# Expert tiles beside every item, gathers ahead of the layers, other PSUM banks, values laid out by ScalarE

### What does this kernel compute?

```python
x = L0_attn_x
xn = _layernorm(x)
x = x + _L0_attn_ref(xn, ...) + _L0_ffn_ref(xn, ...)   # causal linear attention; top-2 experts
xn = _layernorm(x)
x = x + _L1_attn_ref(xn, ...) + _L1_ffn_ref(xn, ...)   # linear attention; the net
return x

# _L0_attn_ref, per head (16 heads of 8):
q, k = elu(q * gate_norm) + 1, elu(k * gate_norm) + 1
kv_cumsum = jnp.cumsum(jnp.einsum('bhtd,bhtm->bhtdm', k, v), axis=2)
out = einsum('bhtd,bhtdm->bhtm', q, kv_cumsum) / (einsum('bhtd,bhtd->bht', q, cumsum(k)) + 1e-05)

# _L0_ffn_ref: y[e] = gelu(h[e] @ W1[e] + b1[e]) @ W2[e] + b2[e] + x, weighted by the two gates of the token
# _L1_ffn_ref, twice (8 heads of 64, window 64, bands of own and previous window):
h = shift_token(x); q, k, v = split(h @ wqkv); q, k = rotary_xpos(l2norm(q) * qs, l2norm(k) * ksc)
x = x + local_attention(q, k, v) @ wo
h = layernorm(shift_token(x)) * lg + lb; a, g = split(h @ w1 + b1)
x = x + (a * gelu(g)) @ w2 + b2
```

### What was edited?

An expert tile stands beside every item of the second pair instead of every other one; the tiles beside its projection and the first steps of the net are gone with that. The second pair's four gathers stand behind its items, ahead of the projection and of the net, instead of in steps 1 to 4 of the net, and its `combine`, norm and transpose follow two or three steps earlier. `gates` of the first pair stands behind `gating` and `elu`. The banks of the net's token shift, of its transposed norm and of its transposed state are others. ScalarE copies the values of layer 0 into `vext`, one instruction for each sequence, where GpSimd did it with four; GpSimd writes the ones beside them once, at its start.

```diff
@@ -195,7 +195,7 @@
                 put("l1_bias", b)
             if i == 4 * b + 10:
                 put("state_T", b, 0)
-        experts(i % 2 and i < ITEMS)
+        experts(i < ITEMS)
 
     first, second = range(U), range(U, B)
     for b in first:
@@ -221,10 +221,10 @@
         put("scatter", 0, c)
     for k in range(4, U * T):
         qkvg(k)
-    put("gates", 0)
     for name in ("gating", "elu"):
         for b in first:
             put(name, b)
+    put("gates", 0)
     for b in first:
         put("q_T", b)
         put("states", b)
@@ -251,10 +251,13 @@
         put("gates_T", b)
         experts(1)
     items(1, beside_second)
+    experts(SLOT_TILES + 2 - at[0])
+    for b in second:
+        put("gather", b, 0)
+        put("gather", b, 1)
     for name in ("att_T", "project0"):
         for b in second:
             put(name, b)
-            experts(1)
     put("layers", 0)
 
     beside = {}
@@ -271,13 +274,11 @@
     linear(0, 0, 2, "early")
     for b in second:
         u = b - U
-        for c in range(2):
-            at_step(2 * u + c + 1, "late", "gather", b, c)
-        at_step(2 * u + 3, "late", "combine", b)
-        at_step(2 * u + 3, "late", "norm1_stats", b)
-        at_step(2 * u + 4, "late", "norm1_power", b)
-        at_step(2 * u + 5, "early", "norm1", b)
-        at_step(2 * u + 5, "late", "state_T", b, 0)
+        at_step(u + 1, "late", "combine", b)
+        at_step(u + 1, "late", "norm1_stats", b)
+        at_step(u + 2, "late", "norm1_power", b)
+        at_step(u + 3, "early", "norm1", b)
+        at_step(u + 3, "late", "state_T", b, 0)
     for l in range(L):
         for p in range(PAIRS):
             for u in range(U):
@@ -529,7 +529,7 @@
         attT_done = sem("attT_done"); attT_ready = sem("attT_ready"); gT_done = sem("gT_done"); gT_ready = sem("gT_ready"); proj_done = sem("proj_done")
         x_base = sem("x_base")
 
-        zeros_set = sem("zeros_set"); zeros_stored = sem("zeros_stored"); chosen = sem("chosen"); counted = sem("counted")
+        zeros_set = sem("zeros_set"); ones_set = sem("ones_set"); zeros_stored = sem("zeros_stored"); chosen = sem("chosen"); counted = sem("counted")
         slots_ready = sem("slots_ready"); tile_experts_ready = sem("tile_experts_ready")
         scattered = [sem(f"scattered{p}") for p in range(PAIRS)]
 
@@ -647,12 +647,12 @@
         QK, SCORE, PB, OB = (0, 1), (2, 3), (4, 5), (6, 7)
         V_BANK, Q_BANK, K_BANK, OT_BANK, WO_BANK = 1, 4, 5, 0, 2
 
-        SHIFT_BANK, HNT_BANK, OUT_BANK, STATE_BANK = (3, 3), (6, 7), (6, 7), (3, 7)
+        SHIFT_BANK, HNT_BANK, OUT_BANK, STATE_BANK = (0, 0), (3, 3), (6, 7), (1, 3)
         HIDDEN_BANKS = ((0, 1), (6, 7), (4, 5))
 
         def state_bank(b, inst):
 
-            return XT_BANK if inst == 0 and b < U else STATE_BANK[b % U]
+            return STATE_BANK[b % U] if inst else XT_BANK if b < U else STATE_BANK[1]
 
 
         LQ, LK, LV, LKV, LNUM, LOT, LOUT = 6, 7, 3, 3, (6, 7), 3, 6
@@ -768,16 +768,10 @@
                     g.tensor_tensor(rstd[:, b, 0:k].rearrange("p k t -> p (k t)"), ve[:, b, 0:k].rearrange("p k t -> p (k t)"),
                                     mhalf[:, 0:k * T], ALU.pow).then_inc(rstd_ready[b], 1)
 
-                def ones_behind_v(b):
-
-                    u = b % U
-                    pool.wait_ge(qkvg_biased, T * (b + 1))
-                    v = a0["vext"][:, u].rearrange("p (t m h) -> p t m h", t=T, h=H0)
-                    g.memset(v[:, :, D0], 1.0)
-                    src = a0["qkvg"][:, u].rearrange("p (t c) -> p t c", t=T)[:, :, 256:384]
-                    for t in range(T):
-                        last = g.tensor_copy(v[:, t, 0:D0], src[:, t].rearrange("p (h m) -> p m h", h=H0))
-                    last.then_inc(v_ready, 1)
+                def ones_behind_v():
+                    for u in range(U):
+                        v = a0["vext"][:, u].rearrange("p (t m h) -> p t m h", t=T, h=H0)
+                        g.memset(v[:, :, D0], 1.0).then_inc(ones_set, 1)
 
                 def k_times_v(p, t, u):
 
@@ -838,6 +832,7 @@
                     g.tensor_tensor(qk, qk, bc(rn[:, b % 2], 2, D1), ALU.mult).then_inc(rotated, 1)
 
                 g.memset(zero_row, 0.0).then_inc(zeros_set, 1)
+                ones_behind_v()
                 pool.wait_ge(consts_loaded, N_CONSTS)
                 for name, i, *rest in plan["POOL"]:
                     if name == "norm_x":
@@ -846,9 +841,6 @@
                         scatter(i, *rest)
                     if name == "gather":
                         gather(i, *rest)
-                    if name == "gates":
-                        for u in range(U):
-                            ones_behind_v(i * U + u)
                     if name == "elu":
                         k_times_v(i // U, 0, i % U)
                     if name == "from_tile" and i % 4 == 0:
@@ -1006,6 +998,15 @@
                         act.wait_ge(qkvg_biased, T * (i + 1))
                         src = a0["qkvg"][:, i % U].rearrange("p (t c) -> p t c", t=T)[:, :, 384:512]
                         a.activation(a0["gn"][:, i % U].rearrange("p (t c) -> p t c", t=T), src, ACT.Tanh, scale=0.5).then_inc(gate_tanh, 1)
+                        if i < U:
+                            act.wait_ge(ones_set, U)
+                        else:
+
+                            act.wait_ge(kv_ready, U * T)
+                            act.wait_ge(state_done, U)
+                        a.activation(a0["vext"][:, i % U].rearrange("p (t m h) -> p t m h", t=T, h=H0)[:, :, 0:D0],
+                                     a0["qkvg"][:, i % U].rearrange("p (t c) -> p t c", t=T)[:, :, 256:384].rearrange(
+                                         "p t (h m) -> p t m h", h=H0), ACT.Copy).then_inc(v_ready, 1)
                     if name == "elu":
                         act.wait_ge(qk_min, i + 1)
                         a.activation(a0["me"][:, i % U], a0["me"][:, i % U], ACT.Exp).then_inc(qk_exp, 1)
```

### What does the profiler show before the change?

The page is one execution under the profiler, slowest core; times in us unless marked ns, Lnnn a source line. Parts: engine busy times, 40 slices in busy tenths (PEclk is TensorE's granted clock), DMA queues, the critical chain, the costliest instruction groups (busy, mean ns, idle before and its releaser), DMA issues. The chain is left out here.

```text
span 723.7 us, 13717 instructions
## 1 busy us (share of the span) xinstructions
PE 603.2 (83%) x5096; PEld 453.1 (63%) x5096; DVE 461.9 (64%) x928; ACT 375.8 (52%) x686; POOL 392.6 (54%) x268
## 2 busy tenths in 40 slices
PE   3548788998877988768898799998899988997877
PEld 3347678887755856456676557665566665575754
DVE  5745575371888036969887765888657877572333
ACT  3026755368424564636676466665638655545221
POOL 3584046014861039898997735888627877360000
PEclk9959999998989999989999999999999999999969
DMA  9934468575623400111101000110101010011001
GB/s 276 321 110 138 113 175 253 147 217 149 202 80 103 111 16 23 37 37 31 32 16 27 21 16 17 23 23 17 30 1 31 16 32 16 16 24 38 1 0 30
DMA packets 41148, 53.62 MB, mean 74 GB/s; under 512 B 5061, under 2 KB 29434, under 8 KB 41082
## 3 DMA queue, kind: packets, MB, share of 16 engines
q1 hardware_dynamic: 39034, 48.54, 24.5%
q0 software_dynamic: 2048, 4.20, 1.9%
HBM read 36.09 MB, written 9.18 MB: 63 GB/s over the span
## 5 line engine op out<-in xcount | busy, mean ns | idle before, releaser
L1503 PE MATMUL ps<-cst,arena 128*128 128x128 f32 x782 | 120.8, 287 | 57.6 <-POOL arena L838 12.8
L1503 PEld LDWEIGHTS ps<-cst,arena 128*128 128x128 f32 x782 | 91.7, 146 | 90.7 <-issue 46.9
L831 POOL TENSOR_TENSOR rn<-ssq,cst 128x16 f32<-128x16 f32 x32 | 94.9, 2964 | 63.0 <-DVE ssq L1345 62.3
L825 POOL TENSOR_TENSOR arena<-arena,tabs 128x512 f32<-128x512 f32 x64 | 95.2, 1508 | 9.9 <-ACT arena L928 9.9
L838 POOL TENSOR_TENSOR arena<-arena,rn 128x1024 f32<-128x1024 f32 x32 | 68.5, 2141 | 34.7 <-DVE arena L1336 31.9
L1327 DVE TENSOR_TENSOR arena<-arena,tabs 128x1024 f32<-128x1024 f32 x32 | 50.9, 1589 | 44.5 <-ACT arena L928 44.5
L1680 PE MATMUL ps<-wqkv,arena 128*128 128x512 f32 x128 | 66.6, 646 | 2.4 <-ACT arena L916 2.0
L791 POOL TENSOR_TENSOR arena<-arena 128x1152 f32<-128x1152 f32 x16 | 34.7, 2188 | 45.7 <-PE ps L1598 27.8
L998 ACT ACTIVATE arena<-ps,arena 128x128 f32<-128x128 f32 x184 | 52.3, 369 | 13.1 <-PE ps L1648 12.8
L928 ACT ACTIVATE arena<-ps 128x1024 f32<-128x1024 f32 x32 | 32.8, 1024 | 45.2 <-PE ps L1680 45.1
L1656 PE MATMUL ps<-arena 128*128 128x128 f32 x368 | 51.5, 285 | 2.8 <-ACT arena L1004 2.3
(11 more groups left out here) (190 smaller groups left out, 1297.4 us busy)
## 6 DMA issues: line engine op xcount, KB each, us to landing
arena<-in_pack SPq DMA_DIRECT2D x46, 515.0 KB, 3.9
arena<-arena SPq DMA_DIRECT2D x56, 130.0 KB, 2.3
slot_rows<-arena SPq DMA_DIRECT2D x2, 1472.0 KB, 11.5
arena<-slot_rows SPq DMA_DIRECT2D x46, 64.0 KB
out_rows<-arena SPq DMA_DIRECT2D x46, 64.0 KB
wqkv<-in_L_ffn_wqkv SPq DMA_DIRECT2D x1, 1536.0 KB
x<-in_x SPq DMA_DIRECT2D x4, 256.0 KB, 4.7
out<-x SPq DMA_DIRECT2D x4, 256.0 KB, 2.6
```

The costliest lines, as they stand in the source:

```text
L825: last = g.tensor_tensor(o[:, :, :, a:a + HD], q[:, :, :, c:c + HD], bc(tabs[:, l, 1, t, :, a:a + HD], 2, H1), ALU.mult)
L831: g.tensor_tensor(rn[:, b % 2], ssq[:, b % 2], mhalf, ALU.pow).then_inc(rn_ready, 1)
L1503: return nc.tensor.transpose(dst, src, ident)
```

### How fast was the old version?

| | before |
|---|---|
| time, median of 3 runs | 717.49 us (716.91 to 721.6) |
| the profiled execution's own time | 725.51 us |
| its span in the profile | 723.7 us |
| PE busy | 603.2 us (83%) |
| DVE busy | 461.9 us (64%) |
| POOL busy | 392.6 us (54%) |
| ACT busy | 375.8 us (52%) |

### Faster or slower?

New time over old: 0.9627, so faster.

The changed kernel takes 694.52 us (694.0 to 696.69, 4 runs) against 719.55 us for the kernel before (now the median of 4 runs), a ratio of 0.9627 with a 95% interval of 0.9576 to 0.9678: 25 us less. The profiled execution of before took 725.51 us, 6 us above its median, and that of after 694.0 us, so differences read off the two profiles add up to 31.5 us.

A forecast was written before the change was run, and what follows sets the result against it. GpSimd was taken to limit the net's first steps and PE the net later. Gains of 12 + 2 + 6 + 1 = 21 us, less 2, made 19 us and a forecast of 698.5 us, between 688 and 710.

The forecast's parts named there:

- 14 for the order: Second pair's new order: 12 us from gathers leaving the net's first steps, 2 us from items and projection.
- The banks, 6 of 19 us: Net's PE waits on shared banks, 12.2 and 6.8 us, end; part returns as data waits, leaving 6 us gained.
- The gathers, 12 us from GpSimd: Net's first steps: four gathers, 19.3 us, leave GpSimd; PE then limits at 10.5 us each, 12 us gained.
- Items and projection, 2 us: Second pair: items grow about 6 us with six more expert tiles, projection shrinks about 8: 2 us gained.
- Gathers ahead of the net, no loss: Gathers, some 20 us, near the items' end delay the net's first rotation; linear attention fills PE, so no loss.
- GpSimd's value copies, 1 us, less 2 for ScalarE's copies and bank conflicts: Ahead of first items, dropping GpSimd's copies gives at most 1 us; ScalarE's added copies and new bank conflicts cost 2.
- The slower side, 726 us: Net's first tile waits for all 20 us of gathers, PE out of work, items 8 us longer: near 726; slower 0.04.

### Why the prediction came out right, with its terms wrong

The forecast of 698.5 us, between 688 and 710, held 694.5 us. The main cause of the 25 us is the PSUM banks: with the three banks alone the kernel before took 701.56 us, 18.4 us less, and with the second pair's order alone (expert tiles, gathers and combine where the change has them, old banks) 714.38 us, 5.6 us less. The forecast had these the other way about: 6 us for the banks and 14 for the order. That the sum came out near was luck: 12 us too little stood against 8 too much.

**The banks, 6 of 19 us: mis-sized.** The step was that PE's waits on the normalised attention output (12.2 us) and of the scores on the shifted copy (6.8 us) come only of shared banks, and that two thirds of them come back as waits for the data. The mechanism was right: with other banks both rows are gone. Six of the seven waits in the first were the transposed norm's, as the step had it; the seventh, 1.4 us, was the transposed state's. But the wait of the transposed norm for its own input rose only from 3.3 to 6.9 us, so of the 19 us some 15 were kept there. And a second cost that I had not counted went with the waits in the profile of before: behind the wait of about 2 us at each of the three block ends (shift, norm and feed-forward after a block's last tiles) the granted clock was 0.52 to 0.56 for about 3.5 us, so that four matmuls which take 1.88 us took 3.44, 3.58 and 3.39. Each of the three block ends became 6.6 us shorter, about 4.7 from PE's waits (6.7 us before, 2.0 after) and 1.9 from the clock: 19.7 us in the profiles. Moving the transposed norm's bank alone gave 5.3 of the 6.6.

**The gathers, 12 us from GpSimd: too much.** GpSimd was the limit of the net's first steps, and four gathers of about 5 us did leave. The step that failed is that PE would then limit these steps at 10.5 us each, 42 us for four: they took 50.4, where before they took 54.0. In the longest of them, 16.9 us, VectorE was the limit: combine and its statistics, moved to steps 1 and 2, stand on VectorE ahead of the linear attention's normalised output, and PE waited 5.9 us for it (2.7 before). From tile 0 to tile 8 the net took 5.9 us less in the changed kernel and 4.0 less with the order alone. With combine put back at its old steps in the changed kernel, tiles 0 to 4 were 5.7 us faster than in the changed kernel, but by tile 8 only 2.5 were left.

**Items and projection, 2 us: two errors that cancel.** I expected the second pair's items to grow by 6 us with six more expert tiles; they took 49.9 us against 51.5, and 51.5 with the order alone, so PE's idle time took the tiles whole. I expected the projection behind them to lose 8 us with its four tiles; it took 13.5 us where before it took 14.0, as PE ran it at a granted clock of 0.50 instead of 1.00. A group of four of its matmuls starts 1.45 us after the last where it was 0.83, and there are eight: 5.0 us given back. The net's first four matmuls took 3.75 us against 1.88 for the same reason.

**Gathers ahead of the net, no loss: held.** GpSimd was done with them at 249.8 us, and waited 1.8 us for the net's first tile before rotating it at 253.0.

**GpSimd's value copies, 1 us, less 2 for ScalarE's copies and bank conflicts: not settled.** Tile 0 of the net starts 2.0 us earlier, but kernels that are alike up to there differ by up to 4 us at this point in their profiles (268.4, 267.9 and 264.6). No run had this part alone.

**The slower side, 726 us: it did not come.** PE had the linear attention's work while the gathers ran, and the items did not grow.

### What carries over to other kernels?

A PSUM bank shared with a tensor whose reader comes late on a busy engine makes PE wait for that reader in order; where PE is the limit, look for waits that a free bank would end, and see whether slow matmuls stand behind them too. When a transfer leaves a step, see which engine's queue the work that it feeds now stands in, and ahead of what. Work taken from beside a thin stretch of PE may cost that stretch its clock, as the projection's 1.00 became 0.50 here.

### What did the hardware show that was not expected?

The granted clock showed its two levels, 1.2 and 2.4 GHz, in places that mattered. The Trainium skill's page TensorE: Matmul & The Clock Gate, in Part 1 on the clock gate, gives the same two levels and lays the lower one to a PE that has stood idle; the 0.52 behind a 2.1 us wait at a block end of the kernel before agrees with that in kind.

The length of a wait does not settle it here, though. With the second pair's order alone the first block end has the same wait, 2.06 us, and the clock behind it stayed at 1.00: the block end took 68.07 us in place of 69.77. With combine put back at its old steps in the changed kernel PE waited 3.0 us just before 307.1 us, and the clock was 1.00 there too.

Nor does PE's busy time settle it. In the changed kernel the projection ran at 0.50 for all of its 13.5 us, with PE busy for 13.45 of them. With 36 transposes put ahead of it, PE had worked through without an idle time above 0.3 us, and the clock still fell to 0.50, after 5.2 us of transposes and 4.2 us of the projection's matmuls of 128 columns, every other pair over 9 rows only. With expert tiles among the same matmuls, in the kernel before, it held 1.00 throughout. What the clock goes by in that stretch stays open.
